# Attention score tiles wider than 512 columns: two equal stretches in place of 512 columns and the rest

## What was changed

Tiles of up to 512 columns (i from 0 to 3) stay as they are. For i from 4 to 7 the (i + 1) * 128 keys are divided into two equal stretches: 320 and 320 columns in place of 512 and 128 for i = 4, 384 twice in place of 512 and 256 for i = 5, 448 twice in place of 512 and 384 for i = 6, and 512 twice as before for i = 7. The second stretch still begins at column 0 of the second bank, so VectorE and ScalarE read and write the scores in two pieces with a gap between them. The mask and the probabilities in SBUF keep their layout.

```diff
--- before.py
+++ after.py
@@ -75,6 +75,19 @@
 
 def p_column(i):
     return P * (i * (i + 1) // 2)
+
+
+def score_halves(tile, i):
+
+    n = (i + 1) * P
+    if n <= 512:
+        return tile[:, 0:n]
+    return tile.rearrange("p (c x) -> p c x", c=2)[:, :, 0:n // 2]
+
+
+def in_halves(row, i):
+
+    return row if i < 4 else row.rearrange("p (c x) -> p c x", c=2)
 
 
 def chunk_of(c):
@@ -751,10 +764,12 @@
                 if n == 0:
                     pe.wait_ge(mod_done, 3)
                 rows_ = slice(i * P, (i + 1) * P)
-                for c in range(0, (i + 1) * P, 512):
-                    end = min((i + 1) * P, c + 512)
-                    ins = three(pe, s_ps[n % 2][:, c:end], q[par][:, 0, rows_], q[par][:, 1, rows_],
-                                k[par][:, 0, c:end], k[par][:, 1, c:end], True, True)
+                pieces = 1 if i < 4 else 2
+                width = (i + 1) * P // pieces
+                for c in range(pieces):
+                    keys = slice(c * width, (c + 1) * width)
+                    ins = three(pe, s_ps[n % 2][:, c * 512:c * 512 + width], q[par][:, 0, rows_], q[par][:, 1, rows_],
+                                k[par][:, 0, keys], k[par][:, 1, keys], True, True)
                 ins.then_inc(scores_done, 1)
 
             def turn_probs(c):
@@ -984,7 +999,6 @@
 
             def exps(g, i):
                 n, par = g * NT + i, g % 2
-                width = (i + 1) * P
                 act.wait_ge(max_done, n + 1)
                 if n == 0:
                     act.wait_ge(hT_lo_done, KB * CHUNKS)
@@ -993,7 +1007,7 @@
                     act.wait_ge(pT_done, SLOTS * (g - 1) + (i if i < 4 else 4 + i) + 1)
                 if g > 1 and i == 0:
                     act.wait_ge(inv_done, NT * (g - 1))
-                act.activation(probs[:, p_column(i):p_column(i + 1)], s_ps[n % 2][:, 0:width], ACT.Exp,
+                act.activation(in_halves(probs[:, p_column(i):p_column(i + 1)], i), score_halves(s_ps[n % 2], i), ACT.Exp,
                                bias=neg_max[:, par, i:i + 1], scale=-1.0, accum_out=row_sum[:, par, i:i + 1]).then_inc(exp_done, 1)
 
             def turned_high(c):
@@ -1306,8 +1320,8 @@
                 dve.wait_ge(scores_done, n + 1)
                 if n == 0:
                     dve.wait_ge(mask_in, 16)
-                s = s_ps[n % 2][:, 0:(i + 1) * P]
-                dve.tensor_tensor_reduce(out=s, in0=s, in1=mask[:, (NT - 1 - i) * P:], scale=-1.0, scalar=-3.0 * MASKED, op0=ALU.add,
+                s = score_halves(s_ps[n % 2], i)
+                dve.tensor_tensor_reduce(out=s, in0=s, in1=in_halves(mask[:, (NT - 1 - i) * P:], i), scale=-1.0, scalar=-3.0 * MASKED, op0=ALU.add,
                                          op1=ALU.min, accum_out=neg_max[:, g % 2, i:i + 1]).then_inc(max_done, 1)
 
             def inverse(g, i):
```

## The computation

```python
# x: (8, 1024, 512) float32; mod holds six shifts, scales and gates per batch entry
def attention(x, wq, wk, wv, wo):           # 4 heads of 128
    q = rope(einsum('btd,hdk->bhtk', x, wq)) * DH ** -0.5
    k = rope(einsum('btd,hdk->bhtk', x, wk)) * DH ** -0.5
    v = einsum('btd,hdk->bhtk', x, wv)
    s = einsum('bhik,bhjk->bhij', q, k)
    s = s - 1e30 * (i < j)                  # causal: row i sees keys 0..i
    p = softmax(s)
    o = einsum('bhij,bhjv->bihv', p, v)
    return reshape(o) @ wo

h = layernorm(x) * (1 + ca) + sa
x = x + ga * attention(h, ...)
h = layernorm(x) * (1 + cb) + sb
x = x + gb * (relu(h @ W1 + b1) @ W2 + b2)
```

## Where the time went without the edit

| | before |
|---|---|
| time, median of 3 runs (lowest to highest) | 2737.14 us (2732.99 to 2740.53) |
| the profiled execution's own time | 2733.99 us |
| its span | 2732.2 us |
| mean granted TensorE clock | 0.989 of full speed |
| TensorE matmul busy | 2630.3 us, 96% |
| VectorE busy | 1647.3 us, 60% |
| ScalarE busy | 1247.4 us, 46% |
| GpSimd busy | 1272.8 us, 47% |
| TensorE busy from 900 to 1000 us, in attention | 98.61 us of 100 |
| VectorE, ScalarE, GpSimd busy in the same stretch | 73.43, 66.08, 78.59 us |

### Its profile

How to read it: one execution, slowest core, us unless ns; L and a number is a source line. 1 busy time by engine, 2 the same in 40 slices (tenths; PEclk the granted TensorE clock), 3 DMA queues, 4 the chain that set the end, 5 groups by cost and what they waited for, 6 DMA issues and landing times.

```text
span 2732.2 us, 34495 instructions
## 1 busy us (share of the span) xinstructions
PE 2630.3 (96%) x12424; PEld 2171.1 (79%) x12424; DVE 1647.3 (60%) x2810; ACT 1247.4 (46%) x2251; POOL 1272.8 (47%) x802
## 2 busy tenths in 40 slices
PE   3999999998999999999889999999999899999999
PEld 1787888877888888888777888888887688888887
DVE  4454455437777777777665544454534866677776
ACT  2333333337666666666433333333333544444443
POOL 2333334459777777777455544454544220011110
PEclk7999999999999999999999999999999999999999
DMA  5977888843333333333256546554565687777775
GB/s 179 224 182 154 176 185 186 171 131 93 113 110 114 112 112 113 108 110 115 90 196 220 185 170 226 198 192 166 209 246 206 210 280 250 240 245 248 256 254 173
DMA packets 260970, 488.08 MB, mean 179 GB/s; under 512 B 45744, under 2 KB 82864, under 8 KB 260800
## 3 DMA queue, kind: packets, MB, share of 16 engines
q1 hardware_dynamic: 260800, 485.89, 58.2%
HBM read 284.35 MB, written 201.46 MB: 178 GB/s over the span
## 4 chain that ended last, share of the span: by engine, by line
PE 83%; DVE 7%; POOL 3%; DMA 2%; ACT 2%; issue 1%; SPq 1%; DVEq 0%; ACTq 0%; POOLq 0%
PE banks L335 27%; PE banks L337 26%; PE banks L336 26%; PE banks L774 3%; DVE banks L1310 2%; DVE pT_lo L1327 1%; DMA ln_stats<-mean_rstd 1%; POOL probs L1597 1%; ACT pT_hi L1005 1%; DVE oT_lo L1337 1%; PE banks L697 1%; POOL w_s L1655 0%; POOL w L1655 0%; DMA qk_rows<-qk_stage 0%; DVE x_group L1410 0%
## 5 line engine op out<-in xcount | busy, mean ns | idle before, releaser
L1597 POOL TENSOR_SCALAR probs<-probs,inv_sum 128x512 f32<-128x512 f32 (+6 forms) x256 | 436.9, 1713 | 164.4 <-DVE inv_sum L1317 161.9
L1113 ACT ACTIVATE operand_hi<-operand 128x512 fp32r<-128x512 f32 x448 | 281.0, 632 | 323.5 <-PE banks L337 279.3
L1446 DVE TENSOR_TENSOR operand_lo<-operand,operand_hi 128x512 fp32r<-128x512 f32 x448 | 328.6, 754 | 162.2 <-ACT operand_hi L1113 159.2
L335 PE MATMUL banks<-h2T_hi,w_hi 128*128 128x512 f32 x1024 | 399.0, 390 | 2.1 <-DVE h2T_lo L1418 1.8
L337 PE MATMUL banks<-h2T_hi,w_lo 128*128 128x512 f32 x1024 | 399.1, 390 | 0.0
L336 PE MATMUL banks<-h2T_lo,w_hi 128*128 128x512 f32 x1024 | 399.1, 390 | 0.0
L335 PE MATMUL banks<-operand_hi,w_combo_hi 128*128 128x512 f32 x896 | 351.2, 392 | 14.7 <-DVE operand_lo L1446 14.4
L336 PE MATMUL banks<-operand_lo,w_combo_hi 128*128 128x512 f32 x896 | 349.6, 390 | 0.0
L337 PE MATMUL banks<-operand_hi,w_combo_lo 128*128 128x512 f32 x896 | 349.6, 390 | 0.0
L1090 ACT ACTIVATE a_stage<-banks,b_columns 128x512 f32<-128x512 f32 x256 | 173.1, 683 | 261.2 <-PE banks L337 246.7
L1327 DVE TENSOR_TENSOR pT_lo<-banks,pT_hi 128x512 fp32r<-128x512 f32 (+3 forms) x384 | 212.7, 554 | 114.1 <-ACT pT_hi L1005 114.0
(11 more groups left out here) (143 smaller groups left out, 5598.4 us busy)
## 6 DMA issues: line engine op xcount, KB each, us to landing
operand<-a_operands SPq DMA_DIRECT2D x224, 512.0 KB, 4.9
a_operands<-a_stage SPq DMA_DIRECT2D x64, 1024.0 KB, 4.7
a_operands<-a_stage SPq DMA_DIRECT2D x64, 768.0 KB, 3.5
qk_rows<-qk_stage SPq DMA_DIRECT2D x128, 256.0 KB, 4.1
xn<-in_x SPq DMA_DIRECT2D x16, 1024.0 KB, 6.1
xt<-in_xT SPq DMA_DIRECT2D x16, 1024.0 KB, 8.1
v_rows<-v_stage SPq DMA_DIRECT2D x64, 256.0 KB, 4.1
x_res<-in_xT SPq DMA_DIRECT2D x64, 256.0 KB, 2.6
```

The source lines that it names most:

```text
L335: pe.matmul(out, a_hi, b_hi, start=start, stop=False)
L1113: act.activation(op_hi[step % RINGS][:], operand[:, r % 4, step % 2, :], ACT.Copy).then_inc(op_hi_done, 1)
L1446: dve.tensor_tensor(op_lo[step % RINGS][:], operand[:, step // 2 % 4, step % 2, :], op_hi[step % RINGS][:].bitcast(F32), ALU.subtract).the ...
L1597: pool.tensor_scalar(p, p, inv_sum[:, g % 2, i:i + 1], None, ALU.mult).then_inc(norm_done, 1)
```

## On the chip

Change in run time: -0.2%.

| | before | after |
|---|---|---|
| time, median of 9 runs each (lowest to highest) | 2735.92 us (2732.99 to 2740.53) | 2730.14 us (2727.69 to 2731.38) |
| ratio after to before, 95% interval | | 0.998 (0.9971 to 0.9988) |
| span of the profiled execution | 2732.2 us | 2729.3 us |
| TensorE matmul busy | 2630.3 us | 2625.1 us |
| VectorE, ScalarE busy | 1647.3, 1247.4 us | 1645.7, 1249.1 us |

The kernel is faster by 5.8 us at the medians, 0.2%. The interval of the ratio, taken of 2735.92 us, is a gain of 3.3 to 7.9 us.

The account below looks back on a forecast made before the run. TensorE was taken to set the pace: the 640-column tile going from 1.07 to 0.96 us, plus 0.05 us behind it, saves 0.11 to 0.16 us a head, 3.5 to 5.1 us for 32; forecast 2733 us, range 2727 to 2740.

Parts of the forecast that it names:

- no change beyond 0.3%: Whole kernel: time within 0.3% of before, chance 0.80; faster by over 0.3% had 0.13, slower by over 0.3% 0.07.
- The way to a slower kernel: VectorE and ScalarE, wide tiles: two-piece form costs 0.5 us a head, 16 us, giving 2749 us; slower by over 0.3%: 0.07.

## Review

### Why the prediction was right

**The main cause.** Dividing 640 columns as 512 and 128 left three passes of 128 columns in every head that were too short to cover the loads of weights. Each pass brings weights of its own, and in the rows their load runs beside the pass ahead of it. The loads start no closer than about 0.113 us apart there, and 128 columns take 0.058 us at the wider passes' 0.45 ns each, so by estimate 3 x 0.055 = 0.165 us of TensorE was lost in each of the 32 heads. Passes of 320 columns take 0.146 us and cover the load. With this one tile divided in halves and nothing else changed, the kernel took 2731.03 us against 2737.57 us for the kernel before, run again beside it, a ratio of 0.9976 (0.9966 to 0.9985), and a head 23.288 us instead of 23.438 us; the full change takes 23.301 us for a head. Every pass of this kernel comes with a load, so no run takes the load away; that it is the load, and not another fixed cost of a pass, is read from the rows: the first pass of 128 columns starts its successor after only 0.06 us, and the time that is missing stands between the starts of the loads and in the wide pass behind.

**The size.** The forecast was 0.11 to 0.16 us a head, 3.5 to 5.1 us in all, and a time of 2733 us in a range of 2727 to 2740 us. In the trace a head became 0.137 us shorter, 4.4 us for 32. The medians differ by 5.8 us, 2735.92 to 2730.14 us, and the interval of the ratio holds gains from 3.3 to 7.9 us, so the 4.4 us of the trace lies within it. Yet with all five divisions that were run the medians gained more than 32 times the head did, by 0.3 to 1.8 us (6.5 against 4.8 us with 640 columns alone); where that comes from is open. With no change beyond 0.3% as the likeliest outcome the forecast was right: the gain is 0.2%.

**That it lies on the path.** The forecast took TensorE as what sets the pace where the tile stands, since the chain of waits stayed on it from behind this tile to the mask step of the widest one. The tile's own passes stand on that chain too. The chain that ended last, before the change (start us, us, what; it puts a pass some 0.2 us later than the timeline does):

```profile
914.62 0.24 PE banks L335
914.86 0.23 PE banks L336
915.09 0.23 PE banks L337
```

That held: the tile's own rows shrink by 0.11 us and the pass behind by 0.05 us, and of this 0.16 us 0.137 us arrives in the time of a head with the full change, 0.149 us with this tile alone divided. The feed-forward starts 4.4 us earlier.

**The other tiles.** The forecast gave 768 and 896 columns no gain, because 256 and 384 columns already go at nearly their proportional rate. With only these two tiles divided in halves a head took 23.454 us against 23.438 us, ratio 1.0 (0.9991 to 1.0009): no gain. The trace has a head 0.016 us longer, and the full change is 0.013 us a head behind the division of 640 columns alone; that this is the division's cost is not shown.

**Load against equal halves.** With 640 columns as 384 and 256 a head took 23.300 us, close to the 23.288 us with halves of this tile alone; with 448 and 192 it took 23.351 us, a little over half of the gain. Equality is not needed. What counts is that the narrower pass has enough columns to last as long as a load, and 256 have them (0.117 us from start to start), 192 (0.086 us of columns) do not.

**The way to a slower kernel.** The forecast's danger was that the two-piece form would cost VectorE and ScalarE some 0.3 us on each wide tile. It costs next to nothing: the mask step of 640 columns takes 823 ns after 824 ns, that of 768 columns 967 ns as before, and the exponent of 640 columns 790 ns as before.

**What the Trainium skill says to it.** The Trainium skill, "TensorE: Matmul & The Clock Gate", section "Back-to-back issue gap", says that the spacing of matmuls in a stream is set by the weight load and the matmul together. The rows of narrow passes agree. Of its sustained figures, about 81 ns a matmul at 128 columns and 131 ns at 512, this case shows neither, at a granted clock of 1.00, the level of 2.4 GHz: passes of 512 columns start 231 ns apart, and narrow ones are held at 113 ns by the loads; here the measurement decides. Its section "LDWEIGHTS (loading the stationary operand)" gives a load 1/1.2 ns for each column of weights, by which an estimate for 128 columns is 107 ns; the trace has the loads 113 ns apart, close to that, though its rows give one load a duration of 188 to 190 ns.

### What to carry to other kernels

Where every pass brings its own weights, price a pass as the longer of its columns and its load, and cut an awkward width so that no piece is shorter than the load: here 640 columns as 320+320 or 384+256 gain 0.14 to 0.15 us a tile over 512+128, as 448+192 only 0.086 us, and cutting 768 or 896 columns anew gains nothing. Read that price from the starts of consecutive passes and loads, since the durations of pipelined matmuls overlap, and look at the pass behind the narrow one too: about a third of the loss stood there (0.05 of 0.16 us). For a gain of 0.2%, the interval between the same instruction of two heads is a far finer measure than one pair of spans: within each trace here the steady heads lie within 0.07 us of each other.

### What the hardware showed that was not expected

The loads run at the same distance of 0.11 us beside passes of 128 and of 192 columns, so that narrowing a pass from 192 to 128 columns frees no time: from the start of the first narrow pass to the start of the pass after the wide one behind them it is 0.57 us with three passes of 128 columns (915.16 to 915.73) and 0.57 us with three of 192 (912.55 to 913.12). Even with three of 256 it is only 0.58 us (912.18 to 912.76).

Dividing 768 columns evenly looks not quite free. The six passes of 384 columns of one head take 1.15 us (917.24 to 918.39) where 512 and 256 took 1.13 us (918.95 to 920.08); over 25 heads, with 768 and 896 columns both in halves, it is 0.016 us a head. But a tile whose passes were left alone differs as much between two kernels: the six passes of 896 columns, 512 and 384, have a median of 1.301 us over the 32 heads before the change and of 1.320 us with only 640 columns divided. So the cause is open; no run was made for it.
